# Converting a hidden layer to fp8 by halves on two engines, in place of whole units in turn

## The chip, the cores and the metric

The kernel runs on all 8 cores of one Trainium2 chip. Each core takes four frames of a video of eight, all 56 x 56 positions of them, and works without the other cores. The metric is the device time of the slowest core in microseconds (us); lower is better. TensorE multiplies matrices, VectorE (DVE in the profile), ScalarE (ACT) and GpSimd (POOL) work element by element, SyncE (SP) issues the DMAs.

## The reference

Two layers work on x of 32 x 56 x 56 x 96 (frames, rows, columns, channels). Layer 0 adds a convolutional mixer and then an FFN, layer 1 a 5 x 5 depthwise convolution with a gate and then an FFN. Both FFNs have this form, with weights of their own, where `q_mul` rounds to a float of 5 exponent and 2 mantissa bits (fp8) and `q_acc` to one of 5 and 10 bits (fp16):

```python
def _qlinear(x, W, b):
    y = q_acc(jnp.einsum('bsk,nk->bsn', q_mul(x), q_mul(W)))
    return q_acc(y + q_mul(b))
h = jax.nn.relu(_qlinear(x, W1, b1))     # 96 -> 384
y = _qlinear(h, W2, b2)                  # 384 -> 96
...
t = t + _L0_ffn_ref(_ln_t(t), ...)       # layer norm over the channels ahead of the FFN
```

The relu's output h is the input of the second `_qlinear`, so it is rounded to fp8 once more. This is the conversion that the change divides.

## The kernel before, in words

The image stays in SBUF as `spat`, 112 positions (two image rows) on the partitions by four frames by 96 channels for each of 28 pairs of image rows. An FFN runs over 29 units: units 0 to 26 are a pair of image rows with four frames (448 columns), units 27 and 28 are the two halves of the last pair with two frames each (224 columns). `frames(n)` is 4 or 2, `POS` is 112.

One unit n of an FFN passes through these steps, each of them on one engine:

- statistics (L297, VectorE), square root (L306, ScalarE), reciprocal (L311, VectorE), normalisation into fp8 (in the first FFN GpSimd: centring L315 and scaling L319; in the second VectorE: `norm_f`, L1142)
- transposition (`tr_f`, L671, TensorE) and its copy to SBUF (`xT_f`, L890, ScalarE)
- the hidden layer of 384 in three blocks of 128 (`hid`, L679, TensorE), its copy as fp16 (`h16`, L898, ScalarE) into one of two or three buffers
- bias and relu in place, three instructions, one a block (`relu`, L1124, VectorE)
- **the conversion to fp8 (`h8`)**: for even units ScalarE (L906), for odd units VectorE (L1133), one instruction for the whole unit, 128 partitions x 3 blocks x 448 columns. It goes into one of two buffers `f_h8`
- the output matmuls (`y`, L688, TensorE: for each frame three matmuls, one a block), their copy as fp16 (`y16`, L912, ScalarE), the bias (`yb`, L1148, VectorE) and the residual addition (`res`, L1301, GpSimd)

The order on every engine is written by hand: a function `turn(k, ...)` lists the steps of one turn, each for a unit that lies some turns back, and the engines meet by semaphores. In the first FFN a turn of VectorE is: reciprocals, `prod` (L1160), `relu(k - 4)`, statistics of the next norm, `c_res` (L1165), `yb(k - 6)`, `h8(k - 4)`, statistics (`bn_f`), `q_mod` (L1155). The first FFN shares its turns with the end of the mixer (`prod`, `c_res`, `q_mod`, and on TensorE `tr_s` L697, `proj` L730, `tr_t` L706, `mod_s` L715, `mod_t` L724). GpSimd's turn there is: scaling, a small product (`d_mr`, L1307) and scaling of the convolution's norm, `res(k - 6)`, centring (`centre_f`). In the second FFN a turn of VectorE is: reciprocal, `relu(k - 3)`, `norm_f(k + 2)`, `yb(k - 6)`, `bn_f(k + 5)`, `h8(k - 3)`; GpSimd does `res` alone. The convolution of layer 1 lies between the two FFNs.

`h8(n)` waits for `relu(n)` and for the output matmuls of unit n - 2, which free its buffer. `y(n)` waits for `h8(n)`, and `h16(n)` for `h8` of the unit that had the same fp16 buffer.

Of the kernel before, what the change touches and what calls it, by code (L numbers as in the profile page):

```python
# [19 lines left out]
ACT = mybir.ActivationFunctionType  # L20
# [11 lines left out]
POS = 2 * W  # L32
# [36 lines left out]
def metaformer(nc, x, strips, frame_taps, weights, ffn_weights_in, constants, out):  # L69
# [112 lines left out]
    with ExitStack() as ctx:  # L182
        def sem(name):
            return ctx.enter_context(nc.semaphore(name))
# [27 lines left out]
        class Norm:  # L212

            def __init__(self, p, slot=0, depth=2):
                self.slot, self.depth = slot, depth
                self.stats = sem(p + "_stats")
                self.sd = sem(p + "_sd")
                self.centred = sem(p + "_centred")
                self.rstd = sem(p + "_rstd")
                self.normed = sem(p + "_normed")  # L220
# [30 lines left out]
        class Ffn:  # L251

            def __init__(self, p):
                self.tr = sem(p + "_transposed")
                self.xT = sem(p + "_xT_ready")
                self.h_mm = sem(p + "_hidden_mm")
                self.h16 = sem(p + "_hidden_fp16")
                self.relu = sem(p + "_relu")
                self.h8 = [sem(p + f"_hidden_fp8_{u}") for u in range(2)]
                self.y_mm = sem(p + "_y_mm")  # L260
                self.y16 = sem(p + "_y_fp16")
                self.yb = sem(p + "_y_biased")
                self.out = sem(p + "_out")
        sF = [Ffn("f0"), Ffn("f1")]
# [57 lines left out]
        h16_bufs = (2, 3)  # L322
        h16_slot = lambda l, n: (f_h16_third[:] if n % h16_bufs[l] == 2 else f_h16[:, n % h16_bufs[l]])[:, :, 0:POS * frames(n)]
        h8_slot = lambda n: f_h8[:, n % 2, 0:HB * HALF].rearrange("p (m n) -> p m n", m=HB)[:, :, 0:POS * frames(n)]
        x_row = lambda n: spat[:, OWN * n:OWN * n + OWN, 0:C]
        row_of = lambda n: min(n, R - 1)
        frames = lambda n: OWN if n < R - 1 else OWN // 2
# [173 lines left out]
        def _(pe):  # L501
# [178 lines left out]
                mm.then_inc(sF[l].h_mm, 1)  # L680

            def y(l, n):
                pe.wait_ge(sF[l].h8[n % 2], n // 2 + 1)
                if n > 0:
                    pe.wait_ge(sF[l].y16, n)
                for j in range(frames(n)):
                    for m in range(HB):
                        mm = nc.tensor.matmul(ps[:, F_Y, C * j:C * j + C], f_h8[:, n % 2, HALF * m + POS * j:HALF * m + POS * j + 128], w2q[l][:, m, :],  # L688
                                              start=(m == 0), stop=(m == HB - 1))
                mm.then_inc(sF[l].y_mm, 1)  # L690
# [42 lines left out]
            def turn(k, u):  # L733
                c, f = rows_only(u), layer(0, u)
                c(tr_s, k)
                f(hid, k - 3)
                c(proj, k - 1)
                c(tr_t, k)
                f(tr_f, k - 2)
                c(mod_s, k)  # L740
                c(mod_t, k)
                f(y, k - 5)
# [16 lines left out]
            def turn(k, c):  # L759
                f = layer(1, c)  # L760
                f(hid, k - 1)
                f(y, k - 4)
                f(tr_f, k + 1)
# [4 lines left out]
        def _(act):  # L768
# [123 lines left out]
            def h16(l, n):  # L892

                act.wait_ge(sF[l].h_mm, n + 1)
                b = h16_bufs[l]
                if n >= b:
                    act.wait_ge(sF[l].h8[(n - b) % 2], (n - b) // 2 + 1)
                nc.scalar.activation(h16_slot(l, n), ps[:, f_bank(l, n):f_bank(l, n) + HB, 0:POS * frames(n)], ACT.Copy).then_inc(sF[l].h16, 1)  # L898

            def h8(l, n):  # L900

                if n % 2 == 0:
                    act.wait_ge(sF[l].relu, n + 1)
                    if n - 1 > 0:
                        act.wait_ge(sF[l].y_mm, n - 1)
                    nc.scalar.activation(h8_slot(n), h16_slot(l, n), ACT.Copy, saturate=False).then_inc(sF[l].h8[0], 1)  # L906

            def y16(l, n):
                act.wait_ge(sF[l].y_mm, n + 1)
# [24 lines left out]
            def turn(k, u):  # L934
                c, f = rows_only(u), layer(0, u)
                c(sT_c, k)
                f(y16, k - 6)
                f(h16, k - 3)
                c(tT_c, k)
                u(sd_d, k - 7)  # L940
                f(xT_f, k - 2)
                f(sd_f, k - 1)
                f(h8, k - 4)
# [12 lines left out]
            def turn(k, c):  # L956
                f = layer(1, c)
                f(sd_f, k + 4)
                f(xT_f, k)
                f(y16, k - 5)  # L960
                f(h16, k - 2)
                f(h8, k - 3)
# [4 lines left out]
        def _(dve):  # L967
# [158 lines left out]

            def h8(l, n):

                if n % 2 == 1:
                    dve.wait_ge(sF[l].relu, n + 1)  # L1130
                    if n - 1 > 0:
                        dve.wait_ge(sF[l].y_mm, n - 1)
                    nc.vector.tensor_copy(h8_slot(n), h16_slot(l, n), saturate=False).then_inc(sF[l].h8[n % 2], 1)  # L1133

            def norm_f(n):

# [30 lines left out]
            def turn(k, u):  # L1167
                c, f = rows_only(u), layer(0, u)
                u(rstd_d, k - 8)
                f(rstd_f, k - 2)  # L1170
                c(prod, k - 1)
                f(relu, k - 4)
                u(bn_d, k - 7)
                c(c_res, k - 1)
                f(yb, k - 6)
                f(h8, k - 4)
                f(bn_f, k - 1)
                c(q_mod, k)
# [24 lines left out]
            def turn(k, c):  # L1203
                f = layer(1, c)
                f(rstd_f, k + 3)
                f(relu, k - 3)
                c(norm_f, k + 2)
                f(yb, k - 6)
                f(bn_f, k + 5)
                f(h8, k - 3)  # L1210
# [199 lines left out]
```

## Time and profile before

| what | us |
|---|---|
| time, median of 3 runs (644.45 to 645.11) | 644.85 |
| the profiled execution's own time | 643.42 |
| its span on the slowest core (core 1), first to last instruction | 641.5 |
| spans of the eight cores | 637.5 to 641.5 |
| first FFN with the end of the mixer | about 328 to 474 |
| convolution of layer 1 | about 481 to 542 |
| second FFN | about 542 to 641 |

The profiled execution's time has 1.9 us around its span. Starts in the profile are counted from the first instruction of the core. Durations of neighbouring instructions of one engine overlap a little in the records, by about 0.08 us on VectorE, so the cost of an instruction to its engine is read from its start to the start of the next.

### The profile page before, as it was taken

The numbers are of one execution on the slowest core, as the hardware profiler recorded it, in microseconds if no ns is written. First come the engines' busy times: TensorE is split into PE (matmuls) and PEld (weight loads), VectorE is DVE, ScalarE is ACT, GpSimd is POOL, SyncE is SP. The second block draws the span as 40 slices with busy tenths as digits, with TensorE's granted clock in tenths as the row PEclk, the third lists the DMA queues.
The fourth block names the chain that finished last, engine by engine and source line by source line (L and its number), as shares of the span: only waits on it lengthen the run. The fifth ranks groups of instructions, "written<-read, shape, count | busy, mean of one in ns | idle before, by whom it ended". The sixth has DMA issues, their size and how long they took to land. (4 is left out here: it accounts for less than half of the span.)

```text
span 641.5 us, 14941 instructions; the slowest of 8 cores (637.5 to 641.5 us)
## 1 busy us (share of the span) xinstructions
PE 584.0 (91%) x5048; PEld 501.1 (78%) x5048; DVE 539.9 (84%) x1435; ACT 455.4 (71%) x906; POOL 335.5 (52%) x411
## 2 busy tenths in 40 slices
PE   5999999999999999999999999999879996777775
PEld 4888888898888888888878878778669995344453
DVE  4767776469999999999978999999965667999997
ACT  3666566688888888888638888878842322798896
POOL 5333334145565555555524788788874763032235
PEclk9999999999999999999999999999959998576555
DMA  8655637337756466544028422222006992012223
GB/s 221 179 155 168 187 99 202 120 90 183 182 161 161 128 161 160 130 128 122 2 65 225 120 71 72 70 69 73 20 1 172 259 234 59 2 45 55 55 55 98
DMA packets 37065, 76.32 MB, mean 119 GB/s; under 512 B 16474, under 2 KB 25114, under 8 KB 36798
## 3 DMA queue, kind: packets, MB, share of 16 engines
q1 hardware_dynamic: 36990, 75.36, 43.9%
q8 instruction: 42, 0.69, 0.5%
q14 instruction: 33, 0.27, 0.2%
HBM read 65.71 MB, written 15.23 MB: 126 GB/s over the span
## 5 line engine op out<-in xcount | busy, mean ns | idle before, releaser
L1301 POOL TENSOR_TENSOR spat<-spat,f_y 112x384 f32<-112x384 f32 (+1 forms) x58 | 59.8, 1032 | 91.7 <-DVE f_y L1148 91.7
L1245 POOL TENSOR_TENSOR p1t<-g1t,tgate 64x392 f32<-64x392 f32 x48 | 48.6, 1013 | 78.4 <-DVE acct L1073 72.6
L688 PEld LDWEIGHTS ps<-w2q,f_h 128*128 128x128 fp8e5 x672 | 43.1, 116 | 51.1 <-issue 32.1
L319 POOL TENSOR_TENSOR a_x<-a_x,st_rstd 112x768 f32<-112x768 f32 x28 | 41.1, 1469 | 64.6 <-DVE st_rstd L311 64.5
L688 PE MATMUL ps<-w2q,f_h 128*128 128x96 fp8e5 x672 | 50.1, 240 | 22.0 <-ACT f_y L912 18.9
L306 ACT ACTIVATE st_rstd<-stats,cols 112x4 f32<-112x4 f32 (+2 forms) x115 | 34.5, 300 | 43.1 <-DVE stats L297 42.6
L614 PE MATMUL ps<-g1s,b_w 112*112 112x108 f32 (+1 forms) x576 | 64.4, 261 | 0.3 <-DVE spat L1062 0.3
L614 PEld LDWEIGHTS ps<-g1s,b_w 112*112 112x112 f32 x576 | 63.6, 178 | 0.6 <-issue 0.6
L898 ACT ACTIVATE f_h<-ps 128x1344 f16<-128x1344 f32 (+1 forms) x49 | 60.9, 1243 | 0.1
L679 PE MATMUL ps<-f_xT,w1q 96*128 96x448 fp8e5 (+1 forms) x174 | 55.1, 438 | 4.2 <-ACT f_h L898 2.0
L614 PE MATMUL ps<-g_x,g_w 112*112 112x108 f32 (+1 forms) x576 | 57.7, 262 | 0.2
L1124 DVE TENSOR_SCALAR f_h<-f_h,b1q 128x448 f16<-128x448 f16 (+1 forms) x147 | 57.4, 443 | 0.5 <-ACT f_h L898 0.4
L614 PEld LDWEIGHTS ps<-g_x,g_w 112*112 112x112 f32 x576 | 57.1, 178 | 0.8 <-issue 0.8
L560 PEld LDWEIGHTS ps<-w_all,a_xB 97*128 97x128 f32 x392 | 48.1, 192 | 11.3 <-issue 11.3
L297 DVE BATCH_NORM_STATS2 stats<-spat 112x6 f32<-112x192 f32 x168 | 51.6, 347 | 2.9 <-POOL spat L1301 2.7
L1079 DVE TENSOR_TENSOR second<-acct,ps 64x196 f32<-64x196 f32 x96 | 49.5, 516 | 0.7
L1255 POOL TENSOR_TENSOR p2t<-g2t,tgate 64x392 f32<-64x392 f32 x48 | 48.6, 1013 | 0.0
L950 ACT ACTIVATE ps<-ps,cols,gate_in 112x448 f32<-112x448 f32 x24 | 16.7, 697 | 44.7 <-PE ps L614 44.7
L560 PE MATMUL ps<-w_all,a_xB 97*128 97x99 f32 x392 | 47.6, 273 | 0.0
L1031 DVE TENSOR_TENSOR b_wt<-tmix,consts 128x512 f32<-128x512 f32 x48 | 33.6, 702 | 14.8 <-PE ps L606 14.7
L831 ACT ACTIVATE b_tx<-second 128x392 f32<-128x392 f32 x48 | 44.5, 926 | 0.0
L997 DVE COPY second<-ps 128x396 f32<-128x396 f32 (+1 forms) x56 | 29.1, 520 | 16.7 <-PE ps L560 13.8
(123 smaller groups left out, 1636.5 us busy)
## 6 DMA issues: line engine op xcount, KB each, us to landing
b_w<-strip_copies SPq DMA_DIRECT2D x24, 593.2 KB, 6.1
g_w<-strip_copies SPq DMA_DIRECT2D x24, 593.2 KB, 6.8
b_w<-strip_copies SPq DMA_DIRECT2D x24, 397.2 KB, 6.2
a_x<-in_x SPq DMA_DIRECT2D x28, 336.0 KB, 3.6
q_scratch<-a_q SPq DMA_DIRECT2D x28, 168.0 KB, 2.8
c_q<-q_scratch SPq DMA_DIRECT2D x28, 168.0 KB, 2.3
c_x<-in_x SPq DMA_DIRECT2D x28, 168.0 KB, 2.3
y<-spat SPq DMA_DIRECT2D x27, 168.0 KB, 2.8
```

Of the source, the lines that this page charges most:

```text
L297: op = nc.vector.bn_stats(stats[:, s.slot + n % s.depth, i, :], src[:, 2 * i:2 * i + 2, :].rearrange("p t c -> p c t"))
L560: mm = nc.tensor.matmul(ps[:, A_T[h], CG * (b - lo):CG * (b - lo) + CG], a_xB[:, n % 2, TP * b:TP * b + TP], wft[:, :], start=True, stop=True)
L614: mm = nc.tensor.matmul(o[:, lo:hi], w[:, POS * (1 - off):POS * (2 - off)], rhs[:, lo + off * OWN:hi + off * OWN], start=(i == 0), stop=(i ...
L679: mm = nc.tensor.matmul(ps[:, f_bank(l, n) + m, 0:POS * frames(n)], w1q[l][:, 128 * m:128 * m + 128], f_xT[:, n % DEPTH, 0:POS * frames(n) ...
L688: mm = nc.tensor.matmul(ps[:, F_Y, C * j:C * j + C], f_h8[:, n % 2, HALF * m + POS * j:HALF * m + POS * j + 128], w2q[l][:, m, :], start=( ...
L831: nc.scalar.activation(b_tx[:, p % 2], t_block_cols(p, TP), ACT.Copy).then_inc(b_tx_in, 1)
L898: nc.scalar.activation(h16_slot(l, n), ps[:, f_bank(l, n):f_bank(l, n) + HB, 0:POS * frames(n)], ACT.Copy).then_inc(sF[l].h16, 1)
L1079: op = nc.vector.tensor_tensor(temp[0:OWNP, :, 2 * p + g], acct[0:OWNP, p % 2, g], ps[OWNP * g:OWNP * g + OWNP, B_TM[p % 3], 0:NT], ALU.add)
L1124: op = nc.vector.tensor_scalar(h16_slot(l, n)[:, m, :], h16_slot(l, n)[:, m, :], b1q[l][:, m:m + 1], 0.0, ALU.add, ALU.max)
L1245: nc.gpsimd.tensor_tensor(p1t[0:OWNP, p % 2], g1t[0:OWNP, p % 2], both(tgate[0:OWNP, 0]), ALU.mult).then_inc(b_p1t, 1)
L1255: nc.gpsimd.tensor_tensor(p2t[0:OWNP, p % 2], g2t[0:OWNP, p % 2], both(tgate[0:OWNP, 1]), ALU.mult).then_inc(b_p2t, 1)
L1301: nc.gpsimd.tensor_tensor(x_unit(n), x_unit(n), f_y[:, n % DEPTH, 0:frames(n)], ALU.add).then_inc(sF[l].out, 1)
```

## The change

`h8(n)` is done by both engines in every unit. VectorE converts the lower half of the frames (two of four, or one of two) in all three blocks, ScalarE the upper half, each in the place in its turn where its whole conversions stood. The two semaphores by parity of the unit become one for each half; both count every unit. `y(n)` waits for the lower half first, and for the upper half ahead of the frame whose matmuls first read into it (a matmul reads 128 columns, 16 of them of the next frame). `h16` waits for both halves of the unit that had its buffer.

```diff
-                self.h8 = [sem(p + f"_hidden_fp8_{u}") for u in range(2)]
+                self.h8_low = sem(p + "_hidden_fp8_low_frames")
+                self.h8_high = sem(p + "_hidden_fp8_high_frames")
...
+        low_frames = lambda n: slice(0, POS * (frames(n) // 2))
+        high_frames = lambda n: slice(POS * (frames(n) // 2), POS * frames(n))
...
             def y(l, n):
-                pe.wait_ge(sF[l].h8[n % 2], n // 2 + 1)
+                pe.wait_ge(sF[l].h8_low, n + 1)
                 if n > 0:
                     pe.wait_ge(sF[l].y16, n)
                 for j in range(frames(n)):
+                    if j == frames(n) // 2 - 1:
+                        pe.wait_ge(sF[l].h8_high, n + 1)
                     for m in range(HB):
...
                 if n >= b:
-                    act.wait_ge(sF[l].h8[(n - b) % 2], (n - b) // 2 + 1)
+                    act.wait_ge(sF[l].h8_low, n - b + 1)
+                    act.wait_ge(sF[l].h8_high, n - b + 1)
...
             def h8(l, n):
-                if n % 2 == 0:
-                    act.wait_ge(sF[l].relu, n + 1)
-                    if n - 1 > 0:
-                        act.wait_ge(sF[l].y_mm, n - 1)
-                    nc.scalar.activation(h8_slot(n), h16_slot(l, n), ACT.Copy, saturate=False).then_inc(sF[l].h8[0], 1)
+                act.wait_ge(sF[l].relu, n + 1)
+                if n - 1 > 0:
+                    act.wait_ge(sF[l].y_mm, n - 1)
+                nc.scalar.activation(h8_slot(n)[:, :, high_frames(n)], h16_slot(l, n)[:, :, high_frames(n)], ACT.Copy, saturate=False).then_inc(sF[l].h8_high, 1)
...
             def h8(l, n):
-                if n % 2 == 1:
-                    dve.wait_ge(sF[l].relu, n + 1)
-                    if n - 1 > 0:
-                        dve.wait_ge(sF[l].y_mm, n - 1)
-                    nc.vector.tensor_copy(h8_slot(n), h16_slot(l, n), saturate=False).then_inc(sF[l].h8[n % 2], 1)
+                dve.wait_ge(sF[l].relu, n + 1)
+                if n - 1 > 0:
+                    dve.wait_ge(sF[l].y_mm, n - 1)
+                nc.vector.tensor_copy(h8_slot(n)[:, :, low_frames(n)], h16_slot(l, n)[:, :, low_frames(n)], saturate=False).then_inc(sF[l].h8_low, 1)
```

## Rows read from the trace of the kernel before

**Rows 1.** The page, its first line.

```profile
span 641.5 us, 14941 instructions; the slowest of 8 cores (637.5 to 641.5 us)
```

**Rows 2.** Busy time by stretch: first FFN, second FFN, both in their steady part.

```profile
core 1: us, PE busy (x) PEld busy (x) DVE busy (x) ACT busy (x) POOL busy (x), PEclk, DMA share, GB/s
347.18:455.47 108.29, 105.88 (x1068) 87.05 (x1067) 106.35 (x294) 89.36 (x166) 86.14 (x105) 1.00 0.31 86
565.46:608.23 42.77, 29.77 (x248) 18.37 (x247) 42.77 (x154) 37.80 (x59) 11.91 (x14) 0.65 0.23 56
```

**Rows 3.** Conversions by line, VectorE and ScalarE: min/median/max ns, starts, forms.

```profile
L1133 DVE CAST f_h<-f_h x24: 614/848/1229, 347.2 to 633.8; 128x1344 fp8e5<-128x1344 f16 x22, 128x672 fp8e5<-128x672 f16 x2
...
L906 ACT ACTIVATE f_h<-f_h x25: 747/1308/1367, 344.3 to 635.5; 128x1344 fp8e5<-128x1344 f16 x23, 128x672 fp8e5<-128x672 f16 x2
```

**Rows 4.** VectorE in order of time, second FFN: start, length, operation.

```profile
585.26 0.61 DVE L297 BATCH_NORM_STATS2 stats<-spat 112x6 f32<-112x192 f32 x2
...
585.88 1.05 DVE L1124 TENSOR_SCALAR f_h_third<-f_h_third,b1q 128x448 f16<-128x448 f16 x3
...
588.08 0.61 DVE L297 BATCH_NORM_STATS2 stats<-spat 112x6 f32<-112x192 f32 x2
588.61 1.23 DVE L1133 CAST f_h<-f_h_third 128x1344 fp8e5<-128x1344 f16 x1
589.75 0.17 DVE L311 RECIPROCAL st_rstd<-st_rstd 112x4 f32<-112x4 f32 x1
589.84 0.79 DVE L1124 TENSOR_SCALAR f_h<-f_h,b1q 128x448 f16<-128x448 f16 x3
...
591.78 0.61 DVE L297 BATCH_NORM_STATS2 stats<-spat 112x6 f32<-112x192 f32 x2
```

**Rows 5.** GpSimd in order of time, second FFN.

```profile
588.23 0.88 POOL L1301 TENSOR_TENSOR spat<-spat,f_y 112x384 f32<-112x384 f32 x1 [1.93 <-DVE f_y L1148]
```

**Rows 6.** VectorE in order of time, first FFN.

```profile
445.87 0.85 DVE L1133 CAST f_h<-f_h 128x1344 fp8e5<-128x1344 f16 x1
446.63 0.61 DVE L297 BATCH_NORM_STATS2 stats<-spat 112x6 f32<-112x192 f32 x2
...
448.41 1.36 DVE L1124 TENSOR_SCALAR f_h<-f_h,b1q 128x448 f16<-128x448 f16 x3
...
450.94 0.61 DVE L297 BATCH_NORM_STATS2 stats<-spat 112x6 f32<-112x192 f32 x2
...
455.47 0.85 DVE L1133 CAST f_h<-f_h 128x1344 fp8e5<-128x1344 f16 x1
```

**Rows 7.** GpSimd in order of time, first FFN, two places.

```profile
360.36 0.82 POOL L319 TENSOR_TENSOR second<-spat,st_rstd 112x384 f32<-112x384 f32 x1
...
446.02 1.44 POOL L1301 TENSOR_TENSOR spat<-spat,f_y 112x384 f32<-112x384 f32 x1 [0.29 <-DVE f_y L1148]
447.41 0.83 POOL L315 TENSOR_TENSOR f_xn<-spat,stats 112x384 f32<-112x384 f32 x1
448.32 0.83 POOL L319 TENSOR_TENSOR f_x<-f_xn,st_rstd 112x384 fp8e5<-112x384 f32 x1
```

**Rows 8.** VectorE, first FFN: long relus, core 1 (two rows), core 7 (last row).

```profile
359.31 2.00 DVE L1124 TENSOR_SCALAR f_h<-f_h,b1q 128x448 f16<-128x448 f16 x3
...
418.88 2.00 DVE L1124 TENSOR_SCALAR f_h<-f_h,b1q 128x448 f16<-128x448 f16 x3
...
406.08 2.00 DVE L1124 TENSOR_SCALAR f_h<-f_h,b1q 128x448 f16<-128x448 f16 x3
```

**Rows 9.** VectorE in order of time, first FFN, unit 27 of two frames.

```profile
470.18 0.61 DVE L1133 CAST f_h<-f_h 128x672 fp8e5<-128x672 f16 x1
470.72 0.16 DVE L311 RECIPROCAL st_rstd<-st_rstd 112x4 f32<-112x4 f32 x1
```

**Rows 10.** GpSimd in the same place.

```profile
470.34 0.97 POOL L1301 TENSOR_TENSOR spat<-spat,f_y 112x384 f32<-112x384 f32 x1 [0.29 <-DVE f_y L1148]
```

**Rows 11.** TensorE in order of time, first FFN, the output matmuls of two units.

```profile
451.74 0.67 PE L688 MATMUL ps<-w2q,f_h 128*128 128x96 fp8e5 x12
...
456.39 0.29 PE L688 MATMUL ps<-w2q,f_h 128*128 128x96 fp8e5 x3
```

## The prediction

> **What bounds the kernel now.** I read the page first, for the span [rows 1], then the chain of waits, to see which stretches can pass a delay on to the end. The chain runs through both FFNs: in the first it alternates between VectorE and TensorE, in the second it stays on VectorE almost alone, so I asked for the busy time of the engines in a steady part of each [rows 2]. The reader is to see two things there. In the second FFN VectorE is busy for all of the 42.77 us, waits included, while ScalarE has 5 us free: what is added to VectorE is added to the time. In the first FFN VectorE (106.35 of 108.29) and TensorE (105.88) are both nearly full, and GpSimd has 86.14. Then I read the two stretches instruction by instruction on VectorE and GpSimd [rows 4 to 8].
>
> What they show is that VectorE's 16-bit operations and GpSimd's additions don't run side by side. In the second FFN GpSimd's addition starts at 588.23 and lasts 0.88 [rows 5]; the cast that VectorE begins at 588.61 takes 1.14 us to the next instruction [rows 4], where one with no such neighbour takes 0.76 (445.87 to 446.63) [rows 6]: a wait of 0.37. In the turn without a cast the wait falls on the relu, 1.05 instead of 0.79, so 0.26 [rows 4]. It goes the other way too: GpSimd's addition at 446.02, issued during a cast, lasts 1.44 [rows 7].
>
> **The price of a half.** Two frames of one unit are 3 runs of 224 columns, and the kernel before already converts exactly this form, in the two-frame units 27 and 28. On VectorE it takes 614 ns against 848 for a whole unit; on ScalarE 747 against 1308 [rows 3]. Counted to the next instruction, VectorE's half is 0.54 (470.18 to 470.72) [rows 9] and the whole 0.76 to 0.77. So the half costs 70% of the whole, not 50%. A pair of units paid VectorE 0.77 once and will pay 2 x 0.54 = 1.08: +0.31. ScalarE pays 1.49 for 1.31: +0.18 a pair, which its idle time covers [rows 2]; uncovered it would be +0.09 a unit, 2.5 us over 27 units. The page "VectorE: DVE Perf Modes" of the Trainium skill (section "Side-by-side: where the cycles go for N=2048 bf16") has a copy whose outermost dimension is odd but equal on both sides run at two elements a cycle; an estimate from it is 0.50 us for the half. The trace's 0.61 is against it, and the sum is by the trace; with the page's figure the first FFN would come to about -0.7 us and the second to about +0.1.
>
> **Second FFN.** Today's turns take 2.82 (585.26 to 588.08, no cast on VectorE) and 3.70 (588.08 to 591.78, with one) [rows 4], 6.52 a pair. Afterwards every turn has a half cast, in the same place behind the two statistics, so each meets the addition of GpSimd that begins just after the bias addition: 3.70 - 0.77 + 0.54 = 3.47. Even units gain 0.65, odd ones lose 0.23. Units 4 to 18 have this pattern: 8 x 0.65 - 7 x 0.23 = +3.6. Units 0 to 2 come before GpSimd's additions: 0.54 - 0.23 + 0.54 = +0.8. In unit 3 and units 19 to 24 the cast starts ahead of the addition, which then delays the relu; there GpSimd is let go earlier (next part), and I take -0.4 for unit 3 and -0.4 for the six. From unit 25 on ScalarE sets the pace; the last whole cast on it shrinks from 1.31 to 0.75 [rows 3], -0.6, with +0.2 for the odd halves it now does there. Sum: 3.6 + 0.8 - 0.4 - 0.4 - 0.4 = +3.2. Bounds: +2.2 if a turn that had no cast pays no more than the bare +0.31 a pair (2.3 over 15 units), +4.4 if the early and late units save nothing.
>
> **First FFN.** Here the half has a second effect. GpSimd's residual addition always queues behind the cast. Behind a whole cast it ends 1.59 after the cast's start (446.02 + 1.44 - 445.87) [rows 6, 7]; behind a half it ends 1.13 after it (470.34 + 0.97 - 470.18) [rows 9, 10]. So GpSimd is released 0.46 earlier, though VectorE only moves on 0.23 earlier. Its next operation, the centring, needs the statistics that VectorE ends about 1.15 after the cast's start (0.54 + two times 0.27 + the tail of the record), so it starts near 1.2 instead of 1.54 (447.41), and the scaling 0.91 later as now, near 2.11 instead of 2.45 (448.32) [rows 7]. VectorE's relu arrives at 2.31 instead of 2.54 (448.41) [rows 6]. Today the scaling is ahead by 0.09 and the relu waits: 1.36 against 0.79. Then it is ahead by 0.20, and the wait is about 0.10 shorter.
>
> A turn with a cast now takes 5.07 (445.87 to 450.94, to just behind the next bias addition); the pair takes 9.60 (445.87 to 455.47) [rows 6], 4.80 a unit. Afterwards every turn is of the first kind: 5.07 - 0.23 - 0.10 = 4.74. TensorE needs 4.65 when nothing holds it (451.74 to 456.39) [rows 11], so VectorE stays the slower by 0.1, and that also covers the one further wait inside the output matmuls. For the 20 steady units 4 to 23: 20 x (4.74 - 4.80) = -1.2. Units 0 to 3 run with VectorE idle now and again: +0.2; the drain +0.1.
>
> The larger term is a race. In some turns with a cast the relu takes 2.00 instead of 1.36 [rows 8]: GpSimd's next scaling, at 360.36, gets in ahead of the relu's third instruction [rows 7]. Core 1 has four such among nine steady turns, core 7 one; over the cores I take one in four. It costs 0.65. Both contenders are timed from the end of the same GpSimd operation, so I expect the odds to stay, but the race is now run in 20 turns, not in 10. On an average core that is 0.25 x 10 x 0.65 = +1.6, on the slowest a little more: +2.0. Sum: -1.2 + 0.3 + 2.0 = +1.1. Bounds: -5.3 if no turn loses the race and TensorE's 4.65 becomes the pace (20 x -0.15 = -3.0, less the 2.6 that core 1 now pays, plus 0.3), +10 if nearly all lose it.
>
> The page "SBUF — State Buffer" of the Trainium skill (section "Who interferes with whom") says that whichever of the two engines comes first keeps the shared ports for its whole instruction. The waits agree, the early release behind the half [rows 10] does not. By the page the first FFN would come to about +3.1.
>
> **Everything else.** The extra wait of ScalarE before its copy of the hidden layer (now for both halves, of a unit two or three back) finds both done turns earlier: nothing. No DMA moves. The two-frame units now pay quarters, a form that no row shows: between nothing saved and 0.3 each against the half, at most 0.6 in all; I take them inside the drains.
>
> **Sum.** +1.1 + 3.2 = +4.3. The profiled execution took 643.42 us (span 641.5 [rows 1]), so about 647.7; the median of the runs is 644.85, 1.4 above it: **649.2 us**.
>
> **Rivals.**
> (1) The race is lost in most turns of the first FFN, say 15 of 20: 15 x 0.65 = 9.8 instead of 4.6 (2.6 of today and 2.0): +5.2, about 654.4. For it: core 1 already loses four of nine. Against: core 7 loses one. Chance 0.15.
> (2) GpSimd is let go only when the half cast ends: the relu's wait stays, the steady turn is 4.84, +2.0 in the first FFN and near +0.7 in unit 3 and the late units of the second: about 652. This is the page's rule on the ports. Against it stand [rows 9, 10]. Chance 0.13.
> (3) Faster: the earlier release lets GpSimd finish so far ahead that the relu hardly waits, the race is not lost any more, and TensorE sets 4.65 a unit: -5.3 in the first FFN against +3.2: about 642.7. It decides if the turn of the first FFN falls below 4.65 on VectorE. For it: VectorE without any wait needs 4.3 a unit (5.07 - 0.57 - 0.23). Against: the centring must wait for the statistics, which come no earlier than VectorE gets to them. Chance 0.10.
> (4) The half costs 0.50, nearer to half of the whole (0.42): 0.12 less a unit, so the second FFN falls to +0.1 and the first, at TensorE's pace (20 x -0.15 + 2.3), to -0.7: about 644.2. Two rows of exactly this form contradict it [rows 3]. Chance 0.03.
>
> **Chances and range.** The forecast, 647.5 to 651.5, has 0.59. The range takes in rivals 1 and 2 in their greater part and leaves out 3 and the worst of 1: 645.5 to 656.0. A difference within 0.2% (1.3 us) is about what a measurement can't tell from none. Faster takes rival 3 and a little of 4: 0.11. Same takes the rest of 4 and the forecast's low end, where both FFNs are at their lower bounds: 0.09. Slower: 0.80.
>
> **What would show it.** In the profile after: VectorE's casts 27 per FFN near 0.61 (or 0.97 where they wait for GpSimd), a period near 3.47 in the steady part of the second FFN, VectorE still without idle time there; in the first FFN a period near 4.74, or 5.4 where the relu takes about 1.9; GpSimd's residual addition ending 1.13 after the cast's start. I am wrong if VectorE shows idle time in the second FFN, if its turn there stays near 3.26, or if the relu's wait in the first FFN vanishes.

## The result, and the profile after

The change made the kernel slower: 651.67 us median against 644.98, a ratio of 1.0116 with a 95% interval of 1.0079 to 1.0153 (runs in which one die was disturbed are left out of the ratios, and of the runs counted below). The prediction was 649.2 in a range of 645.5 to 656.0. The profiled execution took 651.13 us.

Part of that distance is luck of the first runs of the kernel before. The three behind its 644.85 lie below all 31 runs of it that were counted later (the lowest of those is 645.81). The mean span over the eight cores spreads less than the slowest of eight. It was 639.9 in the first profile of the kernel before, 642.8 over the 31 later runs (640.8 to 644.2), and 646.6 over four runs of the kernel after (646.1 to 647.0). So the kernel after is slower by this measure too, but by about 3.7 us and not by 6.7.

The page of the kernel after, its first line, answers to [rows 1]:

```profile
span 649.3 us, 15053 instructions; the slowest of 8 cores (642.4 to 649.3 us)
```

Busy time by stretch, as in [rows 2], on core 7, the slowest now (the same stretch of the first FFN, a steady stretch of the second):

```profile
core 7: us, PE busy (x) PEld busy (x) DVE busy (x) ACT busy (x) POOL busy (x), PEclk, DMA share, GB/s
347.18:455.47 108.29, 106.13 (x1053) 84.35 (x1051) 107.69 (x301) 89.11 (x174) 77.84 (x103) 1.00 0.32 87
574.00:616.00 42.00, 31.80 (x230) 19.40 (x228) 42.00 (x147) 35.31 (x61) 11.04 (x13) 0.50 0.20 50
```

VectorE is still busy for the whole of the steady part of the second FFN, ScalarE is not, and TensorE is not. TensorE's granted clock there is 0.50, the lower of its two levels (1.2 GHz), where it was 0.65 on the mean before [rows 2]. TensorE is idle for about a quarter of that stretch all the same and VectorE never is, so the clock is not what lengthens the turn. The conversions by line, VectorE and ScalarE, answer to [rows 3]:

```profile
L1137 DVE CAST f_h<-f_h x49: 378/614/992, 343.9 to 642.6; 128x672 fp8e5<-128x672 f16 x45, 128x336 fp8e5<-128x336 f16 x4
...
L911 ACT ACTIVATE f_h<-f_h x49: 467/747/836, 345.3 to 642.7; 128x672 fp8e5<-128x672 f16 x45, 128x336 fp8e5<-128x336 f16 x4
```

The half costs VectorE 614 ns, the price that the two-frame units had shown; the quarter of a two-frame unit costs 378. One turn of VectorE in the second FFN, as in [rows 4]:

```profile
570.23 0.61 DVE L298 BATCH_NORM_STATS2 stats<-spat 112x6 f32<-112x192 f32 x2
570.76 0.99 DVE L1137 CAST f_h<-f_h 128x672 fp8e5<-128x672 f16 x1
571.68 0.15 DVE L312 RECIPROCAL st_rstd<-st_rstd 112x4 f32<-112x4 f32 x1
571.76 0.79 DVE L1129 TENSOR_SCALAR f_h_third<-f_h_third,b1q 128x448 f16<-128x448 f16 x3
...
573.70 0.61 DVE L298 BATCH_NORM_STATS2 stats<-spat 112x6 f32<-112x192 f32 x2
```

573.70 - 570.23 is 3.47, the forecast turn: the cast waits for GpSimd's addition (0.99 instead of 0.61) and the relu no longer does (0.79). One turn of VectorE in the first FFN, as in [rows 6], after a turn with a long relu:

```profile
381.24 1.98 DVE L1129 TENSOR_SCALAR f_h<-f_h,b1q 128x448 f16<-128x448 f16 x3
...
389.20 0.61 DVE L1137 CAST f_h<-f_h 128x672 fp8e5<-128x672 f16 x1
389.73 0.60 DVE L298 BATCH_NORM_STATS2 stats<-spat 112x6 f32<-112x192 f32 x2
...
391.50 1.32 DVE L1129 TENSOR_SCALAR f_h<-f_h,b1q 128x448 f16<-128x448 f16 x3
...
394.01 0.61 DVE L1137 CAST f_h<-f_h 128x672 fp8e5<-128x672 f16 x1
```

and GpSimd in both places, as in [rows 7, 10]:

```profile
382.27 0.82 POOL L320 TENSOR_TENSOR second<-spat,st_rstd 112x384 f32<-112x384 f32 x1
...
389.35 0.97 POOL L1305 TENSOR_TENSOR spat<-spat,f_y 112x384 f32<-112x384 f32 x1 [0.65 <-DVE f_y L1152]
390.48 0.83 POOL L316 TENSOR_TENSOR f_xn<-spat,stats 112x384 f32<-112x384 f32 x1 [0.15 <-DVE stats L298]
391.38 0.83 POOL L320 TENSOR_TENSOR f_x<-f_xn,st_rstd 112x384 fp8e5<-112x384 f32 x1
```

The turn is 4.81 (389.20 to 394.01). GpSimd's addition ends 1.12 after the cast's start, as forecast, and the centring then waits for VectorE's statistics. The scaling at 382.27 is the one that the long relu loses to.

Where the time went is best seen by stretches. Each number of the table is worked out from the timelines: the time between two events on one core, as a mean over the eight cores of the profiled execution. "Units 4 to 23" runs from the first relu of unit 4 to that of unit 24, the drain from there to the convolution's first matmul. The head runs from the mixer's first `q_mod` (L1155 before) to the first relu of unit 4, the convolution to the end of its last addition on VectorE (L1192 before), the tail from the first relu of unit 25 to the end. "Long" counts the relus over 1.8 us of the first FFN on one core.

| kernel | head | units 4-23 | drain | convolution | 2nd: to unit 4 | units 4-18 | units 19-24 | tail | long |
|---|---|---|---|---|---|---|---|---|---|
| before | 31.22 | 97.65 | 23.02 | 60.72 | 20.86 | 48.74 | 16.36 | 13.66 | 3.4 |
| after | 31.14 | 100.46 | 22.69 | 61.51 | 21.42 | 52.29 | 15.56 | 13.32 | 7.1 |
| second_only | 31.21 | 97.91 | 23.26 | 62.41 | 21.43 | 52.27 | 15.56 | 13.50 | 4.1 |
| first_only | 31.15 | 101.63 | 22.51 | 61.73 | 20.87 | 48.74 | 16.18 | 13.56 | 8.6 |
| even_ports | 30.90 | 98.14 | 23.27 | 62.40 | 21.01 | 50.89 | 16.02 | 13.49 | 5.8 |
| race_won | 31.14 | 96.17 | 24.47 | 61.44 | 21.89 | 51.92 | 15.56 | 13.32 | 0 |
| before_again | 31.22 | 99.02 | 23.47 | 62.20 | 20.87 | 48.74 | 16.27 | 13.54 | 6.3 |
| both_waits_first | 31.15 | 102.77 | 22.66 | 61.41 | 21.44 | 52.27 | 15.56 | 13.17 | 10.6 |
| scalar_more | 30.73 | 92.51 | 22.56 | 61.64 | 20.27 | 46.86 | 17.49 | 13.80 | 3.5 |
| before_race_won | 31.22 | 95.84 | 25.35 | 62.54 | 21.33 | 48.15 | 16.29 | 13.85 | 11 |

Before to after: second FFN +3.0 (0.56 + 3.55 - 0.80 - 0.34), first FFN +2.4 (-0.08 + 2.81 - 0.33), convolution +0.8, a mean of +6.2 over the cores between these two executions. The slowest core adds its own luck: core 7 now, against core 1 before, spent 2.3 more in the convolution and 3.65 more in the second FFN, 1.0 in the first, and began 0.8 later: +7.8 in span.

### The profile page after: what moved, and what is told of

Read it like the earlier page. It is cut to its first block and busy times, and to the rows that moved or that the text cites. A ratio compares the mean times of both kernels' runs of the same rounds, so it can differ in the third digit from the quotient of the medians.

```text
span 649.3 us, 15053 instructions; the slowest of 8 cores (642.4 to 649.3 us)
## 1 busy us (share of the span) xinstructions
PE 589.4 (91%) x5048; PEld 501.0 (77%) x5048; DVE 545.8 (84%) x1465; ACT 457.4 (70%) x934; POOL 325.4 (50%) x411
## 5 line engine op out<-in xcount | busy, mean ns | idle before, releaser
L1305 POOL TENSOR_TENSOR spat<-spat,f_y 112x384 f32<-112x384 f32 (+1 forms) x58 | 53.3, 920 | 103.7 <-DVE f_y L1152 103.7
L1129 DVE TENSOR_SCALAR f_h<-f_h,b1q 128x448 f16<-128x448 f16 (+1 forms) x147 | 60.0, 460 | 0.7 <-ACT f_h L904 0.6
L682 PE MATMUL ps<-f_xT,w1q 96*128 96x448 fp8e5 (+1 forms) x174 | 56.8, 448 | 3.9 <-ACT f_h L904 1.8
```

Of the source, the lines that this page charges most:

```text
L682: mm = nc.tensor.matmul(ps[:, f_bank(l, n) + m, 0:POS * frames(n)], w1q[l][:, 128 * m:128 * m + 128], f_xT[:, n % DEPTH, 0:POS * frames(n) ...
L1129: op = nc.vector.tensor_scalar(h16_slot(l, n)[:, m, :], h16_slot(l, n)[:, m, :], b1q[l][:, m:m + 1], 0.0, ALU.add, ALU.max)
L1305: nc.gpsimd.tensor_tensor(x_unit(n), x_unit(n), f_y[:, n % DEPTH, 0:frames(n)], ALU.add).then_inc(sF[l].out, 1)
```

## The experiments

In these later comparisons the kernel before spread widely itself (645.8 to 655.0 us, median 648.1 over the 24 runs counted), and the intervals are about 0.4% to each side. Whole times below half a per cent can't be told there; the stretches can, since the second FFN's agree to 0.05 us from core to core. The mean span over the cores, averaged over the runs, helps too: it was 642.7 for these 24 runs.

**The change in one FFN only.** The semaphores and the three waits are chosen by layer. On VectorE, for the change in the second FFN alone (for the first alone the layer is the other):

```diff
             def h8(l, n):
+                if l != 1:
+                    if n % 2 == 1:
+                        dve.wait_ge(sF[l].relu, n + 1)
+                        if n - 1 > 0:
+                            dve.wait_ge(sF[l].y_mm, n - 1)
+                        nc.vector.tensor_copy(h8_slot(n), h16_slot(l, n), saturate=False).then_inc(sF[l].h8[1], 1)
+                    return
                 dve.wait_ge(sF[l].relu, n + 1)
```

> The change in the second FFN alone; the first FFN converts whole units in turn, as before. Theory A (VectorE's half costs 0.61 us instead of 0.42, and VectorE sets the pace of the second FFN): units 4 to 18 of the second FFN take 52.3 us (48.7 before), the first FFN stays at 97.7 for units 4 to 23 on the mean core, the total grows by about 3.0. Theory B (the second wait inside the output matmuls, or ScalarE's extra instruction in every unit, delays the end): VectorE shows idle time in the second FFN, and the growth is one of TensorE's or ScalarE's waits.

Measured: units 4 to 18 of the second FFN 52.27, the first FFN 97.91, as theory A has it. The ratio was 1.0006 (0.9966 to 1.0047), so the growth of 3.0 us, a ratio of 1.0047, is only at its edge. The mean span was 645.4 over ten runs, +2.7. VectorE has no idle time in the second FFN (busy time of the stretch, core 5):

```profile
565.00:610.00 45.00, 34.79 (x250) 21.16 (x248) 45.00 (x158) 38.66 (x68) 11.61 (x13) 0.50 0.19 47
```

> The change in the first FFN alone. Theory A: second FFN as before (units 4 to 18: 48.7 us); first FFN, units 4 to 23: 100.5 on the mean core, against 97.7, of which 1.4 is not from the race of relu and scaling and the rest from some seven long relus a core instead of three; total about +2.5 to +4. A theory that the convolution between the FFNs became slower through the change expects its 0.8 us here too, and none in the kernel with the second FFN alone.

Measured: second FFN 48.74, unchanged; units 4 to 23 of the first 101.63 with 8.6 long relus a core, from 5 on core 0 (99.45 us) to 16 on core 1 (105.93). The ratio was 1.0003 (0.9957 to 1.0049); the expected +2.5 to +4 does not show in it. The mean span was 644.4 over nine runs, +1.7. The convolution took 61.73 here and 62.41 in the kernel whose first FFN is as before. So the two halves of the change don't touch each other, and the convolution's 0.8 us belongs to neither.

**The same half, walked with an even outermost count.**

```diff
+                parts = lambda a: a[:, :, low_frames(n)].rearrange("p m (a b) -> p a m b", a=2)
-                nc.vector.tensor_copy(h8_slot(n)[:, :, low_frames(n)], h16_slot(l, n)[:, :, low_frames(n)], saturate=False).then_inc(sF[l].h8_low, 1)
+                nc.vector.tensor_copy(parts(h8_slot(n)), parts(h16_slot(l, n)), saturate=False).then_inc(sF[l].h8_low, 1)
```

> The change as it is, but VectorE's half is walked as 2 frames x 3 blocks x 112 columns, not as 3 blocks x 224: the same elements to the same places. Theory A (an outermost count of three leaves one of two ports idle for a third of the cast): the cast falls from 0.61 to about 0.50, the turn of the second FFN from 3.47 to 3.36, units 4 to 18 there from 52.3 to 50.6, total about +3.5 to +4 against the kernel before. GpSimd's addition behind the cast ends 1.24 after the cast's start instead of 1.12, if a port is let go when its own part is done. Rival (the half is slow because its runs are short or strided): 0.61 or more, total unchanged at about +6.8.

VectorE of this kernel, core 4, a cast of the first FFN and one of the second, each with the next instruction:

```profile
393.43 0.50 DVE L1138 CAST f_h<-f_h 128x672 fp8e5<-128x672 f16 x1
393.85 0.61 DVE L298 BATCH_NORM_STATS2 stats<-spat 112x6 f32<-112x192 f32 x2
...
588.25 0.88 DVE L1138 CAST f_h<-f_h 128x672 fp8e5<-128x672 f16 x1
589.05 0.17 DVE L312 RECIPROCAL st_rstd<-st_rstd 112x4 f32<-112x4 f32 x1
```

and the GpSimd addition behind the first of them:

```profile
393.59 1.09 POOL L1306 TENSOR_TENSOR spat<-spat,f_y 112x384 f32<-112x384 f32 x1 [0.65 <-DVE f_y L1153]
```

The same 672 elements to the same places cost 0.50 instead of 0.61, 0.42 instead of 0.53 to the next instruction, so it is neither their number nor the length of the runs (112 now) that made the half dear, but how it is walked. Units 4 to 18 fell to 50.89 (50.6 expected), 1.4 of the 3.55. The addition ends 1.25 after the cast's start (1.24 expected), later than the 1.12 behind the slower cast. The total came out at 0.9962 (0.9918 to 1.0005) of the kernel before: the expected +3.5 to +4 us was missed. That expectation starts from the +6.8 of the first comparison, in which the kernel before was lucky. The mean span was 643.7 over nine runs, +1.0 against the 24 runs of the kernel before.

**The race decided.** GpSimd computes its small product a second time ahead of the scaling that the relu races with:

```diff
+                nc.gpsimd.tensor_tensor(d_mr[:, slabs_of(n)], moment(i, 1, frames(n)), st_rstd[:, i, 0:frames(n)], ALU.mult).then_inc(d_again, 1)
+                pool.wait_ge(d_again, n + 1)
                 nc.gpsimd.tensor_tensor(d_mr[:, slabs_of(n)], moment(i, 1, frames(n)), st_rstd[:, i, 0:frames(n)], ALU.mult).then_inc(nD.centred, 1)
```

> The change as it is, and in the first FFN GpSimd computes its small product (L1311) twice, which puts its second scaling of each turn about 0.3 us later. Theory A (a race between the relu's third instruction and this scaling): no relu of 1.9 to 2.0 is left, all of 1.33; units 4 to 23 take 96.2 us on every core, against 98.7 to 102.7, and the total falls to about +2.5 against the kernel before. Rival (the long relus come from GpSimd being short of time): they stay or become more, and the total grows by some us.

VectorE's relu, core 3:

```profile
392.71 1.33 DVE L1130 TENSOR_SCALAR f_h<-f_h,b1q 128x448 f16<-128x448 f16 x3
```

and GpSimd beside it:

```profile
393.38 0.23 POOL L1312 TENSOR_TENSOR d_mr<-stats,st_rstd 112x4 f32<-112x4 f32 x1
393.69 0.20 POOL L1314 TENSOR_TENSOR d_mr<-stats,st_rstd 112x4 f32<-112x4 f32 x1
394.02 0.82 POOL L321 TENSOR_TENSOR second<-spat,st_rstd 112x384 f32<-112x384 f32 x1
```

No long relu is left, and units 4 to 23 take 96.14 to 96.20 on every core: adding work to GpSimd took 4.3 us off the stretch's mean. The drain, where the same work is added, grew by 1.8, which I had not expected, so 2.5 of the 4.3 are left. In the second FFN, which the edit does not touch, units 4 to 18 took 51.92 instead of 52.29; no run explains that. The ratio was 0.9948 (0.9907 to 0.9988); +2.5 us was missed here too. The mean span was 644.1 over eleven runs, +1.4, so the two measures of the whole time disagree on the sign.

> The kernel before with GpSimd's small product computed twice, as in the run race_won. If the race alone makes the steady part of the first FFN differ from core to core, units 4 to 23 take 96.1 us on every core here too (96.7 to 100.7 without the second product), so that without the race the change would add no more than 0.1 us there (96.17 with it). If the change has another cost in that stretch, the two kernels differ by more.

The edit is the same, on the kernel before. Units 4 to 23 took 95.82 to 95.86 on every core, close to the 96.1. But the way there was another: the relu takes 1.93 in nearly every turn with a cast, and the bias addition of the next turn no longer waits (VectorE):

```profile
388.60 1.93 DVE L1125 TENSOR_SCALAR f_h<-f_h,b1q 128x448 f16<-128x448 f16 x3
...
395.42 0.35 DVE L1149 TENSOR_TENSOR f_y<-f_y,b2q 112x384 f16<-112x384 f16 x1
```

GpSimd beside that relu:

```profile
388.39 0.85 POOL L316 TENSOR_TENSOR f_xn<-spat,stats 112x384 f32<-112x384 f32 x1
389.32 0.82 POOL L320 TENSOR_TENSOR f_x<-f_xn,st_rstd 112x384 fp8e5<-112x384 f32 x1
...
390.75 0.82 POOL L320 TENSOR_TENSOR second<-spat,st_rstd 112x384 f32<-112x384 f32 x1
```

and the bias addition of the kernel before, core 1, in the same place of a turn:

```profile
366.20 0.89 DVE L1148 TENSOR_TENSOR f_y<-f_y,b2q 112x384 f16<-112x384 f16 x1
```

So this relu is long for another reason. It meets the centring and then the first scaling, and is over at 390.53, before the second scaling starts: the race is not run at all. What the relu loses the bias addition gains, and the two turns together take 9.64 against 9.61 in the kernel before without a lost race. The control is therefore not clean: with GpSimd's order of events fixed the stretch takes 95.84 without the change and 96.17 with it, but the order is not the same one. A count of long relus alone is not a price.

**The kernel before once more, and the waits of the output matmuls.**

> The kernel before once more, unedited, for the spread of the convolution between the FFNs from core to core and from execution to execution. If the change has no hand in it, its mean over the cores lies in the same band as in the kernels with the change, 60.7 to 62.4 us, and single cores reach 63 or more. If the change made the convolution slower, it stays near 60.7 here.

Measured: convolution 62.20 on the mean core (60.79 to 65.22), 1.5 more than in the first profile of the same kernel and within the band of all the others. The change has no hand in it. Long relus: 6.3 a core instead of 3.4, and 99.02 for units 4 to 23.

```diff
                 pe.wait_ge(sF[l].h8_low, n + 1)
+                pe.wait_ge(sF[l].h8_high, n + 1)
...
-                    if j == frames(n) // 2 - 1:
-                        pe.wait_ge(sF[l].h8_high, n + 1)
```

> The change as it is, but the output matmuls of a unit wait for both halves before the first of them, with no wait in between. Theory A: nothing changes, the second FFN's units 4 to 18 take 52.3 us, the steady turn of the first FFN 4.81. Theory B (the wait between the matmuls costs time): the first FFN's turn falls towards TensorE's 4.65 and the second FFN gets faster.

Measured: second FFN 52.27, and the first no faster (102.77, with 10.6 long relus). The wait between the matmuls costs nothing that shows.

**The load moved instead of divided.** From the kernel before, whole conversions:

```diff
-                if n % 2 == 0:
+                if l == 0 or n % 3 != 1:
                     act.wait_ge(sF[l].relu, n + 1)
...
-                if n % 2 == 1:
+                if l == 1 and n % 3 == 1:
                     dve.wait_ge(sF[l].relu, n + 1)
```

> The kernel before, with whole conversions, but ScalarE does all of them in the first FFN and two of three (n mod 3 not 1) in the second. Theory A (VectorE sets the pace, ScalarE has room): second FFN, units 4 to 18, from 48.7 to about 46.7 us (VectorE's mean turn 3.11 instead of 3.26); first FFN, units 4 to 23, near TensorE's 4.65 a unit, 93 to 95 us, without long relus; total about -5 to -7. Rival (the ends of the units come later because one engine converts a whole unit, or ScalarE becomes the bound at 4.5 and 3.0 a unit): no gain or a loss.

Busy time of this kernel in both steady parts (core 0):

```profile
347.00:440.00 93.00, 93.00 (x951) 78.56 (x949) 87.33 (x252) 90.02 (x159) 69.46 (x91) 1.00 0.40 108
570.00:610.00 40.00, 28.79 (x248) 17.96 (x247) 40.00 (x148) 39.28 (x61) 11.51 (x13) 0.69 0.23 57
```

The first FFN is TensorE's now (93.00 of 93.00, 4.63 a unit: 92.51 / 20), the second is still VectorE's, with ScalarE at 39.28 of 40.00. Units 4 to 18 take 46.86 (46.7 expected), but units 19 to 24 take 1.1 longer than before, so the second FFN gains only about 1 in all; most of the gain is the first FFN's. The ratio is 0.9863 (0.9810 to 0.9916): faster than the kernel before, and the fastest of all that were run. That is more than the 5 to 7 us expected. The long relus did not vanish as expected (3.5 a core); units 4 to 23 are at TensorE's pace all the same.

## Why the prediction came out as it did

- **VectorE bounds the second FFN.** Right: no idle time in its steady part before or after, and the kernel that takes conversions off VectorE brings units 4 to 18 from 48.74 to 46.86.
- **The price of the half.** Right: 614 ns where nothing holds it. The run even_ports shows that the walk is the cause: with an even outermost count the same elements take 0.50. The four forms fit a split of the outermost count in two: by the columns of the larger part, 224 take 0.378, 336 take 0.50, 448 take 0.614 and 672 take 0.848, about 1.05 ns for each column more. A whole unit also has three blocks, but they lie end to end in its buffers, and the trace has it as one run of 1344, which divides evenly. "Vector Engine (DVE) Microarchitecture Reference" of the Trainium skill (section "5.1 Performance modes — why throughput varies by op and dtype") says that the first port takes the larger half of an odd outermost count; these times agree with it.
- **Second FFN, +3.2.** Right in sum, +3.0. The steady units were put at +3.6 and measured +3.55; to unit 4 +0.4 (0.8 - 0.4) against +0.56; units 19 to 24 -0.4 against -0.80; tail -0.4 against -0.34.
- **First FFN, the turn.** The early release was right (1.12 against 1.13). The term that came of it was mis-sized: the centring started 1.28 after the cast's start (390.48 - 389.20), not 1.2, the scaling 2.18 and not 2.11, so the relu waited longer than I took, and the turn is 4.81 and not 4.74. Over 20 units that is +1.4: the -1.2 was in truth about nothing (96.12 to 96.18 for the stretch without a lost race, by the fit of the next point).
- **First FFN, the race.** This step and the turn are the two that missed, each by about 1.3 us. That the race is run in twice as many turns was right, and the runs before_again, first_only and both_waits_first bear it out. So was the price. The table's count has to be cleaned first: with the old first FFN every core has a relu of 1.92 or 1.93 in unit 20 that is of the cheap kind seen in before_race_won. Counting in units 4 to 23 only those of 2.00 (1.98 with the new first FFN), the stretch is 96.12 plus 0.65 for each on all 24 cores of before, second_only and before_again, and 96.18 plus 0.65 for each on all 24 of after, first_only and both_waits_first, to 0.04 us. What was off is how often the race is lost. The one in four was read from one execution, which had 2.4 in 10 turns; the two others with the old first FFN had 2.8 and 4.5, the three with the new one 6.6, 8.4 and 10.1 in 20 turns. Between the means of the three that is +3.4 us for units 4 to 23, where the prediction had -1.2 + 2.0 = +0.8. Three executions on each side leave it open whether the odds of a turn rose (0.32 to 0.42). With the head and the drain the new first FFN is 2.7 dearer in these profiles; the mean span of first_only, +1.7 over nine runs, says that on the whole it is less.
- **The convolution**, taken as unchanged, is unchanged by the change, but its spread over executions (means of 60.7 to 62.5) moved the first comparison by 0.8 and the slowest core by more.
- **The rivals.** The ports let go at the end of the cast (2): refuted, the addition ends 1.12 after a half's start and 1.25 after one walked evenly. Faster (3): VectorE's turn stayed above TensorE's pace. The half at 0.50 (4): not in this form. The race lost in most turns (1): not in the first profile, but on single cores (16 long relus on core 1 of first_only).

The forecast of 649.2 lies 2.5 under the measured median; the first FFN's two terms and the convolution's luck make it up, and the drain, forecast +0.1 and measured -0.33, hides a little of it. Against the later runs of the kernel before, the change costs about 3.7 on the mean core and the forecast +4.3 is the higher of the two. So how near the number came depends on which runs of the kernel before it is held against. That it lies in the range owes something to the width of the range, as both terms of the first FFN were off in the same direction.

## What to carry to other kernels

Dividing an operation over two engines pays only where the engine that bounds the stretch gets less of it: here VectorE went from 0.77 for every second unit to 0.54 for each. The odd number of blocks is one part of that. Walked evenly, two halves still take 0.84 against 0.77, and the cast meets GpSimd's addition in every turn of the second FFN, so units 4 to 18 stay at 50.89 against 48.74. Read the price of the new form from an instruction that already has it, and count it on the engine without idle time. Where two engines shut each other out, look for races in the steady pattern, and take their odds from several executions: one trace says that there is a race, not how often it is lost.

## What the runs showed of the hardware

A GpSimd addition that queues behind VectorE's cast is let go before the cast ends, and by how the cast is walked: in the steady turns of the first FFN it ends 1.59 after the start of a whole cast that holds VectorE for 0.77 [rows 6, 7], 1.12 after a half over three blocks (0.53) and 1.25 after the faster half over two frames (0.42). "SBUF — State Buffer" of the Trainium skill (section "Who interferes with whom") has the pair held for the whole instruction; the odd half, which frees GpSimd earlier than the shorter even one, is against that here. The numbers fit a port that is free as soon as its own share is done. An addition that nothing holds takes 0.88 [rows 5], so these three begin their work about 0.71, 0.24 and 0.37 after the cast's start; at 1.05 ns a column, the smaller parts of 672, 224 and 336 columns would be done after an estimated 0.71, 0.24 and 0.35. No run measured the ports themselves.
